# Context to feature rows by transfers, one reciprocal per 512 tokens, and the value product's two halves side by side

**Profiler page.** The page is one execution under the profiler, slowest core; times in us unless marked ns, Lnnn a source line. Parts: engine busy times, 40 slices in busy tenths (PEclk is TensorE's granted clock), DMA queues, the critical chain, the costliest instruction groups (busy, mean ns, idle before and its releaser), DMA issues. The chain is left out here.

```text
span 1912.2 us, 41418 instructions
## 1 busy us (share of the span) xinstructions
PE 1720.7 (90%) x15628; PEld 754.9 (39%) x15628; DVE 1501.3 (79%) x2306; ACT 1397.7 (73%) x2709; POOL 643.3 (34%) x1036
## 2 busy tenths in 40 slices
PE   3879999999999998998496799999999999998994
PEld 2322223223223235898273222232223223237894
DVE  4979999999999973544555999999999999935544
ACT  4479998998898986443234589988998998894441
POOL 4700033153243332575014600141333153243663
PEclk9889999999999999999696999999999999999997
DMA  3332232210010003675203200100100110024676
GB/s 118 129 135 77 84 116 96 99 44 20 22 43 27 15 18 122 199 247 167 88 1 99 86 22 20 37 22 20 37 28 21 34 47 20 5 88 134 217 244 200
DMA packets 93204, 155.15 MB, mean 81 GB/s; under 512 B 29712, under 2 KB 56848, under 8 KB 93008
## 3 DMA queue, kind: packets, MB, share of 16 engines
q1 hardware_dynamic: 83920, 133.78, 22.1%
q0 software_dynamic: 9088, 18.76, 2.8%
HBM read 93.93 MB, written 56.44 MB: 79 GB/s over the span
## 5 line engine op out<-in xcount | busy, mean ns | idle before, releaser
L1012 DVE TENSOR_REDUCE nmax<-ps 128x2 f32<-128x1024 f32 x1024 | 1180.9, 1215 | 91.5 <-PE ps L1578 89.1
L837 ACT ACTIVATE pbuf<-ps 128x512 f32<-128x512 f32 x2048 | 1106.4, 597 | 132.9 <-PE ps L1564 111.6
L1593 PE MATMUL ps<-pbuf,vst 128*32 128x256 f32 x8192 | 655.1, 392 | 19.8 <-ACT ct L814 19.8
L1578 PE MATMUL ps<-ks,qs 48*128 48x512 bf16 x2048 | 398.6, 387 | 28.6 <-DVE nmax L1012 19.6
L1564 PE MATMUL ps<-qs,ks 51*128 51x512 bf16 x2048 | 410.1, 389 | 12.7 <-DMA qs<-nm_scratch 12.1
L1593 PEld LDWEIGHTS ps<-pbuf,vst 128*32 128x32 f32 x8192 | 163.8, 108 | 398.7 <-issue 228.2
L1564 PEld LDWEIGHTS ps<-qs,ks 51*128 51x128 bf16 x2048 | 103.9, 93 | 422.1 <-ACT pbuf L837 354.2
L544 POOL CAST nm<-negm 128x16 bf16<-128x16 f32 x64 | 13.0, 203 | 718.5 <-DVE negm L1020 718.5
L886 ACT ACTIVATE mh<-ps,wt 128x256 f32<-128x256 f32 x312 | 126.1, 470 | 144.5 <-PE ps L1702 144.5
L674 POOL DMA_INDIRECT y_scratch<-ysb,goes x156 | 151.2, 969 | 86.0 <-DVE ysb L1365 50.7
L1702 PE MATMUL ps<-mx,wt 128*128 128x256 f32 x624 | 151.8, 387 | 3.1 <-DVE mx L1347 3.1
(11 more groups left out here) (236 smaller groups left out, 1225.6 us busy)
## 6 DMA issues: line engine op xcount, KB each, us to landing
wt<-in_w SPq DMA_DIRECT2D x78, 578.0 KB, 3.9
rows_scratch<-wt SPq DMA_DIRECT2D x52, 417.5 KB, 4.4
part_scratch<-qkv SPq DMA_DIRECT2D x32, 384.0 KB, 2.6
ks<-part_scratch SPq DMA_DIRECT2D x384, 32.0 KB
qs<-part_scratch SPq DMA_DIRECT2D x384, 32.0 KB
xt<-rows_scratch SPq DMA_DIRECT2D x78, 130.0 KB
qkv<-y_scratch SPq DMA_DIRECT2D x16, 512.0 KB, 7.1
y_scratch<-ysb,goes POOLq DMA_INDIRECT x156
```

The lines of the kernel that those rows point to most:

```text
L837: act.activation(pbuf[:, step % 3, u, :], ps[:, s_bank(i), :], ACT.Exp, scale=SCALE).then_inc(s_taken, 1)
L1012: dve.tensor_reduce(nmax[:, half, kh, 4 * j + 2 * u:4 * j + 2 * u + 2], ps[:, bank:bank + 2, :], AX.X, ALU.max, negate=True).then_inc(max_ ...
L1578: last = mm(ps[:, bank + hb, :], qs[G % 3][rows, pair, first:first + P], ks[G % 3][rows, pair, kh * 512:kh * 512 + 512], start=True, stop= ...
L1593: last = mm(ps[32 * u:32 * u + 32, PV_BANK, cut], vst[G % 2][:, s % 8, u, :], pbuf[:, (G * 16 + s) % 3, u, cut], start=(s % 8 == 0 and par ...
```

**Starting point.**

| | before |
|---|---|
| time, median of 3 runs | 1914.98 us |
| profiled execution: its own time | 1914.12 us |
| profiled execution: span | 1912.2 us |
| TensorE (PE) busy | 1720.7 us, 90% |
| VectorE (DVE) busy | 1501.3 us, 79% |
| ScalarE (ACT) busy | 1397.7 us, 73% |
| GpSimd (POOL) busy | 643.3 us, 34% |
| the maxima on VectorE | 1180.9 us in 1024 instructions |
| the exponentials on ScalarE | 1106.4 us in 2048 instructions |

**Task.**

```python
h = _layernorm(x, g, b)
q, k, v = ((h @ W).reshape(Bb, Ss, H, Dh) for W in (Wq, Wk, Wv))   # H = 16 heads of Dh = 8
scores = jnp.einsum('bqhd,bkhd->bhqk', q, k) / jnp.sqrt(jnp.float32(Dh))
attn = jax.nn.softmax(scores, axis=-1)
ctx = jnp.einsum('bhqk,bkhd->bqhd', attn, v).reshape(Bb, Ss, Dd)
x = x + ctx @ Wo
m = _layernorm(x, ln2_g, ln2_b)
# then softmax gates, the two best of 8 experts for each token, gelu(m @ W1) @ W2, weighted sum
```

**Change tried.** The values carry 8 columns of ones instead of one, so each head has 8 rows of context and 8 equal rows of sums. `keep_context` stays; the SyncE queue then moves the rows of both kinds to the feature rows of a chunk (`send_heads`, 8 transfers for each half group). Once per chunk VectorE takes the reciprocal of the 128x512 sums (`shares`) and GpSimd multiplies (`share`); the result is the operand of the product with Wo. The two transposes, the division of each half group and the copy of the turned chunk go, and the maxima's ring holds maxima alone. On TensorE both parts of `weigh` stand behind the second `top` of a step. Among the first expert tiles the jobs of the last chunk move by one tile.

```diff
     if b is not None and gi < 2:
-        put(0, "cx", 2 * b + gi)
         put(2, "wo", 2 * b + gi)
...
-LATE = (("wo", LAST - 1), ("cx", LAST), ("wo", LAST), ("zt", LAST - 1), ("lg", LAST - 1), ("zt", LAST),
-        ("lg", LAST), ("pre", BATCH - 1), ("cnt",))
-LATE_AT = {0: LATE[2:3], 1: LATE[3:4], 2: LATE[4:5], 3: LATE[5:6], 4: LATE[6:7], 7: LATE[7:9]}
+LATE = (("wo", LAST - 1), ("wo", LAST), ("zt", LAST - 1), ("lg", LAST - 1), ("zt", LAST), ("lg", LAST),
+        ("pre", BATCH - 1), ("cnt",))
+LATE_AT = {1: LATE[1:2], 2: LATE[2:3], 3: LATE[3:4], 4: LATE[4:5], 5: LATE[5:6], 8: LATE[6:8]}
...
+            def send_heads(layer, g, half):
+
+                b, gi = g // 4, g % 4
+                c = 2 * b + half
+                sp.wait_ge(ct_ready, 2 * (layer * GROUPS + g) + half + 1)
+                if c >= 4:
+                    sp.wait_ge(s_filled, S_SLOT[layer, "wo", c - 4] + 1)
+                for h in range(GH):
+                    to = slice(gi * 32 + h * DH, gi * 32 + (h + 1) * DH)
+                    for a in range(2):
+                        row = 32 * h + a * DH
+                        sp.dma_start(heads_in[to, c % 4, a, :], ct[row:row + DH, :]).then_inc(heads_landed[half], 16)
...
-                    last = pool.memset(vst[i][:, :, :, DH:DH + 1], 1.0)
+                    last = pool.memset(vst[i][:, :, :, DH:2 * DH], 1.0)
...
+            def share(layer, c):
+
+                n = layer * CHUNKS + c + 1
+                pool.wait_ge(heads_landed[c % 2], 16 * 4 * 2 * GH * (layer * BATCH + c // 2 + 1))
+                pool.wait_ge(share_ready, n)
+                pool.tensor_tensor(heads_in[:, c % 4, 0, :], heads_in[:, c % 4, 0, :], heads_in[:, c % 4, 1, :],
+                                   ALU.mult).then_inc(heads_ready, 1)
...
                 act.wait_ge(pv_done, 16 * G + 8 * half + 8)
+                if half:
+                    act.wait_ge(heads_landed[0], 16 * 2 * GH * (G + 1))
+                elif G:
+                    act.wait_ge(heads_landed[1], 16 * 2 * GH * G)
                 act.activation(ct[:, :], ps[:, PV_BANK, :], ACT.Copy).then_inc(ct_ready, 1)
...
-            def context(layer, g, half):
-
-                i = M_SLOT[layer, "ctx", g, half]
-                dve.wait_ge(max_filled, i + 1)
-                src = ps[:, m_bank(i), :].rearrange("p (t h n) -> p t h n", t=4, h=GH)
-                rd = rden[:, half, :].rearrange("p (t h) -> p t h", t=4)
-                chain.link(dve.reciprocal(rd, src[:, :, :, DH]))
...
+            def shares(layer, c):
+
+                dve.wait_ge(heads_landed[c % 2], 16 * 4 * 2 * GH * (layer * BATCH + c // 2 + 1))
+                dve.reciprocal(heads_in[:, c % 4, 1, :], heads_in[:, c % 4, 1, :]).then_inc(share_ready, 1)
...
-                        if s == 4 and g >= 1:
-                            context(layer, g - 1, 1)
-                        if s == 12 and g >= 0:
-                            context(layer, g, 0)
+                        if s == 15 and g % 4 == 3 and g >= 0:
+                            shares(layer, g // 4 * 2)
+                        if s == 8 and g % 4 == 0 and g >= 4:
+                            shares(layer, g // 4 * 2 - 1)
...
                 if i == 0:
                     residual(layer, LAST - 1)
+                    shares(layer, LAST)
...
-                        weigh_late(layer, g, s, 0)
                         if g >= 0:
                             score(layer, g, s, 2)
                             score(layer, g, s, 3)
                         if g + 1 < GROUPS:
                             top(layer, g + 1, s, 1)
-                        weigh_late(layer, g, s, 1)
-                        if s == 4 and g >= 1:
-                            turn_context(layer, g - 1, 1)
-                        if s == 12 and g >= 0:
-                            turn_context(layer, g, 0)
+                        for part in range(2):
+                            weigh_late(layer, g, s, part)
...
-                turn_context(layer, GROUPS - 1, 1)
-                late_aside(layer, ("cx", LAST))
```

More of the change, by code:

```diff
@@ L107, in asides @@
         put(1, "cnt")
-        put(14, "cx", CHUNKS - 2)
     if g == -1:
@@ L162, in max_slots @@
                     order += [(layer, "m", g + 1, s, 0), (layer, "m", g + 1, s, 1)]
-                if s == 4 and g >= 1:
-                    order.append((layer, "ctx", g - 1, 1))
-                if s == 12 and g >= 0:
-                    order.append((layer, "ctx", g, 0))
-        order.append((layer, "ctx", GROUPS - 1, 1))
     return {key: i for i, key in enumerate(order)}
@@ L173 @@
 S_LAST = [S_SLOT[layer, "s", GROUPS - 1, 15, 3] + 1 for layer in range(2)]
-M_LAST = [M_SLOT[layer, "ctx", GROUPS - 1, 1] + 1 for layer in range(2)]
+M_LAST = [M_SLOT[layer, "m", GROUPS - 1, 15, 1] + 1 for layer in range(2)]
 def s_bank(i):
@@ L227, in macaron @@
         qkv = sb("qkv", [P, 3 * TILES * D])
-        cx = qkv[:, 0:TILES * D]
+        heads_in = qkv[:, 0:4096].rearrange("p (c a n) -> p c a n", c=4, a=2)
         small = sb("small", [P, sum(w for _, w in SMALL)])
@@ L245, in macaron @@
         wo_out, x2, x2b = (sb(n, [P, 512])[:, :] for n in ("wo_out", "x2", "x2b"))
-        cxt, mtf = ([sb(f"{n}{i}", [P, 512])[:, :] for i in range(2)] for n in ("cxt", "mtf"))
+        mtf = [sb(f"mtf{i}", [P, 512])[:, :] for i in range(2)]
         zn2 = sb("zn2", [P, 2, 2, KT, WIDE])
@@ L283, in macaron @@
             nmt = at_("nmt", [P, 2, P], BF16)
-            rden = at_("rden", [P, 2, 16])
         with ExitStack() as phase:
@@ L333, in macaron @@
         pv_done, ct_ready = sem("pv_done"), sem("ct_ready")
+        heads_landed = [sem(f"heads_landed{i}") for i in range(2)]
+        share_ready, heads_ready = sem("share_ready"), sem("heads_ready")
         split_done = [sem("k_split"), sem("q_split")]
@@ L433, in attend @@
                         stack_max(layer, g, 1)
+                    if g >= 1:
+                        send_heads(layer, g - 1, 1)
                     if g < 0:
@@ L438, in attend @@
                         stack_max(layer, g + 1, 0)
+                    if g >= 0:
+                        send_heads(layer, g, 0)
                     if g < 0:
@@ L443, in attend @@
                         clear_rows(range(CLEARS * (g + 1) // 8, CLEARS * (g + 2) // 8))
+                send_heads(layer, GROUPS - 1, 1)
             def clear_rows(pieces):
@@ L659, in send @@
                 b = BATCH - 1
+                share(layer, LAST - 1)
                 root(layer, LAST - 1)
+                share(layer, LAST)
                 root(layer, LAST)
@@ L665, in send @@
                 for i in range(MOE_TILES):
-                    if i == 5:
+                    if i == 6:
                         add_before(layer, b)
-                    if i == 6:
+                    if i == 7:
                         pool.wait_ge(copied, 2 * (layer + 1))
@@ L683, in attend @@
                     b, gi = mixed_batch(g), g % 4
+                    if b is not None and gi == 0:
+                        share(layer, 2 * b)
                     if g >= 0:
@@ L704, in attend @@
                             split_chunk(layer, c)
+                    if b is not None and gi == 0:
+                        share(layer, 2 * b + 1)
                     if b is not None and gi < 2:
@@ L774, in aside @@
                                    bank.rearrange("p (t n) -> p t n", t=4), ACT.Copy).then_inc(s_taken, 1)
-                elif what == "cx":
-                    act.activation(cxt[job[1] % 2], bank, ACT.Copy).then_inc(s_taken, 1)
                 elif what == "wo":
@@ L846, in late_aside @@
                 what = job[0]
-                if what == "cx":
-                    ins = act.activation(cxt[job[1] % 2], bank, ACT.Copy)
-                elif what == "zt":
+                if what == "zt":
                     ins = act.activation(mtf[job[1] % 2], bank, ACT.Identity, scale=cols[:, 2:3], bias=cols[:, 3:4])
@@ L891, in mix @@
                             late_aside(layer, job)
-                    if i in (1, 3):
+                    if i in (1, 4):
                         copy_rows(layer, LAST - 1 if i == 1 else LAST)
@@ L1107, in late_work @@
                     residual(layer, LAST - 1)
+                    shares(layer, LAST)
                 if i == 1:
                     rows_out(layer, LAST - 1)
+                if i == 2:
                     residual(layer, LAST)
-                if i == 2:
+                if i == 3:
                     rows_out(layer, LAST)
-                steps = {4: (0, 2), 5: (2, 9), 6: (9, 17), 7: (17, 21), 8: (21, 27)}
+                steps = {5: (0, 2), 6: (2, 9), 7: (9, 17), 8: (17, 21), 9: (21, 27)}
                 for k in range(*steps.get(i, (0, 0))):
                     gate_step(layer, b, k)
-                if i == 8:
+                if i == 9:
                     list_counts(layer)
-                if i == 9:
+                if i == 10:
```

(10 more changed lines are left out.)

**Forecast.** The prediction took VectorE as the bound and summed 1915 - 31 (divisions) + 43 (reciprocals) - 28 (waits given back) + 4 (layer ends) = 1903 us, between 1884 and 1926; faster 0.55, same 0.22, slower 0.23.

**Effect.** The edit cost 9.5% of the run time.

The changed kernel takes 2093.7 us (median of 4 runs, 2084.8 to 2104.0) against 1913.26 us (the kernel before, now the median of 4 runs): 1.0947 times the kernel before, 95% interval 1.0884 to 1.1009. It is 180 us slower.

The account below looks back on a forecast made before the run.

Parts of the forecast that it names:

- a gap each time that the change halves: TensorE's order alternates between matmul shapes twice a step; fewer changes of shape were counted within the 28 us given back.
- I take VectorE as the bound, and cost the change there: Among a layer's scores: VectorE, busy 38.41 of 40 us and unable to overlap its own work, sets the time.
- The rival that the prediction named: Waits come from ScalarE's copies and stay, long reciprocals decide: 1931 us; no chance of its own, slower overall 0.23.
- The reciprocals' length: On VectorE, 512 elements take about 3.6 us; 12 of 16 reciprocals stand among the maxima: 43 us more.
- Removed divisions and given-back waits: On VectorE among the maxima: divisions with their reciprocals go, 31 us less; waits for TensorE shrink, 28 us less.
- The layer ends: Last reciprocal and transfers delay the first tiles, one transpose and division go: 2 us more per layer, 4 in all.
- the prediction's half: Of 56 us that VectorE waits for TensorE before maxima, half, 28 us, is given back, as ScalarE is too full.
- The predicted sum of -12 us: Whole kernel: 1915 - 31 + 43 - 28 + 4 = 1903 us.

**Why the prediction was wrong.**

Forecast were 1903 us, between 1884 and 1926; measured were 2093.7 us, 180 us over the kernel before.

**The main cause** of the 180 us is TensorE's new order, with both parts of the product behind all four scores. Put alone into the kernel before, it cost 131 us (1912.1 to 2042.8); undone alone in the changed kernel, it gave back 139 us (2093.7 to 1954.9). The prediction counted the order as a gain ("a gap each time that the change halves"). The gain is real and small: the product takes 1.00 us in one piece instead of 0.57 us twice, 0.14 us a step. But, as the timeline shows, the fourth score waits for a bank that the first exponential frees, the scores have three banks, and the product now stands between that score and the next ones. Step, exponential and product became one loop of 2.61 us, in which ScalarE is dry for 0.55 us and VectorE waits too; before, a step held 2.22 us of TensorE's work and 2.3 us of maxima. With the order put alone into the kernel before, an average step among the maxima grew by 0.25 us (119.5 us in 480 steps), at a granted clock no lower than before (0.969 against 0.962). With the product together in another place, behind the third head's scores, the kernel before took 2000.6 us: so 42 us of the loss hang on the place behind the fourth scores. In the other place ScalarE still ran dry, for 0.33 us in the step looked at, and the kernel stayed 86 us over the one before; that this is a second loop of the same kind is argued from the timeline, not shown by a run.

**The step that failed** is "I take VectorE as the bound, and cost the change there". VectorE was one of three nearly full engines, not the only bound, and its times were added up as if TensorE's order could not become one. TensorE was even fuller (38.86 of 40 us against 38.41) and was set aside as soft, and VectorE as unable to overlap its own work, though 1024 maxima of 1.215 us each kept it busy for only 1180.9 us. Busy shares of 96 to 97% for two engines said how little room there was; which wait closes a loop had to be read from the order of instructions and the number of banks. The rival that the prediction named, all waits stay and the reciprocals decide at 1931 us, did not hold this mechanism either.

**The reciprocals' length was right, their price was not.** Estimated were 3.6 us each and 43 us for 12 among the maxima; a reciprocal takes 3.34 us, 40 us in all. Cutting them to 16 columns, in the kernel with the product's two parts apart again and the last transfers of a layer on ScalarE's queue, gave 71 us (1938.8 to 1867.8); in the changed kernel itself it gave 46 us (2093.7 to 2047.8). In the groups with maxima the gain was 61.4 us, of which 12 x (3.34 - 0.25) = 37 us are VectorE's own time. The rest goes with what stands behind each reciprocal: TensorE has both maxima's banks full and stands for 2.77 to 3.06 us, and in the 8 us after that the granted clock is 0.60 to 0.79, with a part of them at 1.2 instead of 2.4 GHz. What the hole and the clock cost one by one was not measured. The Trainium skill describes this in "TensorE: Matmul & The Clock Gate", section "HAM oscillation — how this bites in real kernels": a long enough wait for transfers between pieces of matmul work makes the next piece start at the lower clock, each time anew. This trace agrees in the outcome, with a wait for VectorE in the place of the page's longer waits for transfers: 0.60 to 0.79 behind each of the 12 holes, and 1.00 around two of the short reciprocals.

**Removed divisions and given-back waits: the direction was right.** With the parts apart, the last transfers on the other queue and the reciprocals cut to 16 columns, the kernel took 1867.8 us, 47 us under the kernel before (1914.8 beside it); it leaves out the reciprocals of the other 496 columns. Its groups with maxima took 45.5 us less than before (1218.5 to 1173.0). The 31 us of divisions, less 3 us for the twelve short reciprocals, leave some 17 us given back, as an estimate; predicted were 28, and the prediction's half was a guess. Of the changed kernels that leave nothing out the best took 1938.8 us, 1.4% more than the kernel before.

**The layer ends: 28.9 us in the profiled spans against 4 predicted.** The prediction counted the last reciprocal and the transfers, 2 us more per layer, but not the transfers' place in SyncE's queue, where they held up the loads of the first expert tiles; TensorE waited 10.41 us for the first rows. From ScalarE's queue the same eight transfers took 16 us off the median (1954.9 to 1938.8), and the wait was gone; what stayed of the 28.9 us in that profile was 4.7, near the 4 predicted.

The predicted sum of -12 us had the order, worth 131 to 139 us of loss, as part of a gain, 43 of the reciprocals' 71 us, and a seventh of the layer ends'.

**What to carry to other kernels.**

Before two pieces of work are put side by side on an in-order engine, follow the ring of buffers: find the instruction in front of them that waits for a bank, and see how long the engine that frees it must then live on the banks that are filled. Here the banks that were filled gave ScalarE too little work (2.07 us for all four heads) to cover a loop of 2.61 us with 1 us of product in it, and the order that saves 0.14 us a step cost 0.25 us net. A long instruction on the engine that empties a two-bank ring cost more than its length here, because of the hole that it left and the slower clock behind it; and a queue that waits for a late result should not stand ahead of loads that could go early.

**What the runs showed of the hardware.**

A reciprocal costs time per element: 128x512 took 3344 ns and 128x32 353 ns, 6.2 ns an element, while VectorE's addition of two 128x512 tiles took 690 ns, so the reciprocal took 4.8 times as long. The Trainium skill says in "VectorE: DVE Perf Modes", section "First, the fixed hardware budget", that the reciprocal is an iterative division with a repeat count of 8. No run here shows the repeat count itself. At 128x16, the size used before, the length hardly shows (248 ns).

A short hole can be enough to bring the granted clock down. In the changed kernel the 12 reciprocals among the maxima left holes of 1.78 or 2.20 us in TensorE's work; in the 8 us behind them the granted clock was 0.50 to 0.79 in 11 cases and 1.00 in one.

The clock went down, and stayed down, without a long hole. In the last group of layer 0 of the changed kernel there are no maxima left, and TensorE waited at most 0.47 us at a time for banks (0.25 to 0.47 before the clock fell, 0.26 in each step after); the granted clock fell, and the group took 57.2 us against 39.5 us in layer 1. Busy time, with the clock behind POOL:

```profile
760.00:770.00 10.00, 8.97 (x88) 3.17 (x88) 8.11 (x11) 7.48 (x16) 0.67 (x4) 1.00 0.04 8
770.00:780.00 10.00, 9.01 (x62) 2.48 (x54) 5.50 (x26) 6.74 (x14) 7.15 (x11) 0.63 0.17 47
780.00:790.00 10.00, 9.48 (x60) 2.36 (x59) 0.00 (x0) 5.22 (x11) 7.66 (x8) 0.50 0.19 60
```

It stayed at 0.50 to the group's end. In the changed kernel with the reciprocals cut to 16 columns and the product still together it was layer 1's last group that took 54.9 us and layer 0's that took 39.5, so it is not bound to one layer; whether it moves from run to run of one kernel is not known, since each was profiled once. With the product's parts apart again all last groups took 33.6 to 34.1 us.
